# Post-norm decoder layer on 8 cores: cross queries projected in two halves by head over both token tiles, context keys split ahead of the first norm

## The chip, the cores and the metric

One Trainium2 chip, 8 cores, one program on all of them. The time is that of the device in microseconds, for the slowest core. The profile is of one execution, on its slowest core, core 5.

## What is computed

A decoder layer with layernorm behind each residual sum, on x of shape (4, 512, 512) and a context of (4, 64, 256), all float32:

```
x = layernorm(x + attn(x))           # latent attention, 16 heads
x = layernorm(x + xattn(x, ctx))     # cross attention, 16 heads of 32, 64 context keys
x = layernorm(x + ffn(x))            # 6 routed experts + 2 shared ones

def xattn(x, y):                     # heads of 32
    q = ln(x @ Wq + bq)              # per head, scale qn_w, bias qn_b
    k, v       = ln(y[:48] @ Wk + bk), y[:48] @ Wv + bv
    k_dca, v_dca = ...               # the last 16 context rows, weights of their own
    ctx = softmax(q k^T * s) v + softmax(q k_dca^T * s) v_dca
    return ctx @ Wo + bo
```

## The kernel before

Two cores share a batch row, so each core has 256 query tokens: two tiles of 128 (`QT = 2`). The program has three parts, each a block with a program for every engine: `attention_phase`, `cross_phase`, `ffn_phase`. A block ends when all its engines have ended, so no engine starts the next part before the slowest one is through. Inside a part the order of every engine is written out by hand, and semaphores (`wait_ge`) tie the engines together. Each engine works strictly in its own order.

A float32 product is made of three passes in fp32r: each operand is split into a rounded part `_hi` (a copy, mostly by ScalarE) and the rest `_lo` (a subtraction on VectorE or GpSimd), and TensorE adds hi*hi, hi*lo and lo*hi (`three`).

**The attention part** runs 16 periods, one for each head n. In a period, on ScalarE (`period`, L751 to L793), the probabilities' transposes are copied, the softmax of the next head is taken for tile 0 and tile 1 (`softmax`, L711), head values are copied (`keep_values`, L734), and weights of a coming pair of heads are rounded (`split_vo`, L702). `split_vo(j, 1)` is followed on GpSimd by `split_vo(j)` (L1120), and TensorE's `values` (L483) waits for that. Behind the 16 periods come the turned context keys: ScalarE writes `kT` and its rounded part `kT_hi` (L802, L807), VectorE the rest `kT_lo` (L1075), and GpSimd spreads each over four head masks, `kb_hi` and `kb_lo` (L1176). Beside it VectorE takes the moments of the norm from Y (`bn_stats` L1059, `bn_aggr` L1065) and normalises tile 1 (L1072), ScalarE tile 0 (L862). TensorE runs 8 matmuls that nobody reads (`fill`, L591) and then turns x1 (L603).

**The cross part.** TensorE: 4 filling matmuls (L1324), then `project_q(t)` for each token tile t: the bias rows (L1279, a 64-row operand `sel` against `rows`), 8 matmuls of 512 columns with the rounded x (L1282), 4 with its rest (L1285). Tile t has its own PSUM bank Q[t]. A query is normed by head: ScalarE squares (L1395), VectorE sums (L1464), ScalarE takes the root (L1400), VectorE inverts and multiplies (L1469, L1471). TensorE turns the result (`turn_q`, L1292), ScalarE copies it as `qT_hi` (L1406), VectorE writes `qT_lo` (L1477). There are four blocks d of four heads (128 channels). `open_scores(d)` (L1302) begins the bank of block d with the query bias, `scores(d, t)` (L1265, the line of `product`) adds the product for tile t: 3 matmuls of 256 columns. `open_output(t)` puts x1 and a bias row into Y[t] (L1318, L1319). VectorE's `shift(d)` takes the maxima and subtracts them (L1487, L1491), ScalarE's `exponential(d)` (L1412) follows, VectorE's `invert(d)` sums and inverts (L1497, L1499), GpSimd scales (`scale_probs`, L1241), TensorE turns the probabilities (`turn_probs`, L1334), ScalarE and VectorE split them (`keep_probs` L1416, `split_probs` L1505), and `attend`, `keep_heads`, `split_heads` and `output` follow (L1265, L1421, L1510). Between these, ScalarE rounds the first experts' weights in halves (`split_gu_hi`, L1600) and GpSimd takes their rest (`split_gu_first`, L1611), which waits for the second half. The part ends in 8 filling matmuls (L1324), the norm and the turned x2 (L1272).

Since tile t holds all heads of its 128 tokens, no block of scores is complete before both tiles are normed, turned and split:

```
turn_q(0)
open_scores(0); open_scores(1); open_output(0)
turn_q(1)
for t in range(QT):
    scores(0, t); scores(1, t)
open_output(1)
for d in range(2, DT): open_scores(d); scores(d, 0); scores(d, 1)
```

**The expert part** begins with 4 filling matmuls (L1773) and then the products of 8 experts (L1733, L1748).

Of the kernel before, what the change touches and what calls it, by code (L numbers as in the profile page):

```python
# [9 lines left out]
ALU = mybir.AluOpType  # L10
# [107 lines left out]
def attention_phase(nc, kept, dram):  # L118
# [7 lines left out]
    with ExitStack() as ctx:  # L126
# [480 lines left out]
        def _(act):  # L607
# [142 lines left out]
            def period(n):  # L750
# [115 lines left out]
        def _(dve):  # L866
# [189 lines left out]
            split_values(H - 1)  # L1056
            for t in range(QT):
# [16 lines left out]
            dve.wait_ge(s["kv_parts"], 3)  # L1074
            dve.tensor_tensor(kT_lo[:, :, :], kT[:, :, :], f32(kT_hi[:, :, :]), ALU.subtract).then_inc(s["k_scaled"], 1)  # L1075
# [105 lines left out]
def cross_phase(nc, kept, experts, dram):  # L1181
# [8 lines left out]
    with ExitStack() as ctx:  # L1190
# [5 lines left out]
        sq, qn = m.sb("xsq", [P, QT, D]), m.sb("xqn", [P, QT, D])  # L1196
        var, dev, inv_dev = (m.sb(n, [P, QT, XH]) for n in ("xvar", "xdev", "inv_dev"))
# [19 lines left out]
        QT_OUT, PT, C, X = V, Q, V, SC  # L1217

# [42 lines left out]
        def _(pe):  # L1261
# [13 lines left out]
            def project_q(t):  # L1275

                tokens = slice(t * P, (t + 1) * P)
                pe.wait_ge(kept["xT_hi_ready"], t + 1)
                pe.matmul(Q[t][:, :], sel[:, 0, :], rows[:, :], start=True, stop=False)  # L1279
                for k in range(DT):  # L1280
                    for w in (wq_hi, wq_lo):
                        pe.matmul(Q[t][:, :], xT_hi[:, k, tokens], w[:, k, :], start=False, stop=False)  # L1282
                pe.wait_ge(kept["xT_ready"], t + 1)
                for k in range(DT):
                    mm = pe.matmul(Q[t][:, :], xT_lo[:, k, tokens], wq_hi[:, k, :], start=False, stop=k == DT - 1)  # L1285
                mm.then_inc(s["q_done"], 1)
# [18 lines left out]
            def scores(d, t):  # L1305
                pe.wait_ge(s["qT_lo"], t + 1)
# [84 lines left out]
        def _(act):  # L1391
            def square(t):

                act.wait_ge(s["q_done"], t + 1)
                act.activation(sq[:, t, :], Q[t][:, :], ACT.Square).then_inc(s["squared"], 1)  # L1395

            def root(t):

                act.wait_ge(s["var_done"], t + 1)
                act.activation(dev[:, t, :], var[:, t, :], ACT.Sqrt, bias=eps[:, 0:1], scale=1.0)\  # L1400
# [760 lines left out]
```

## Time and profile before

| | us |
|---|---|
| median of 3 runs | 278.05 (277.89 to 278.18) |
| the profiled execution | 276.79 |
| its span, core 5 | 275.0 |
| spans of the 8 cores | 272.8 to 275.0 |
| TensorE busy | 248.1 (90%) |
| VectorE, ScalarE, GpSimd busy | 196.4, 161.3, 152.0 |
| granted TensorE clock, mean by core | 0.972 to 0.988 |

The span runs from the first to the last instruction of a core. The last line is the share of TensorE's full clock that the chip granted; a matmul of 512 columns starts 0.23 us after the one ahead of it at the full clock and 0.43 us at half. An engine's busy share is a mean over parts with different limits, so each part is read by itself: the timeline shows every instruction with its start and length, and in square brackets how long its engine stood idle ahead of it and what ended that.

### The profile page before, as it was taken

How to read it: one execution, taken by the hardware profiler on the slowest of the kernel's cores; microseconds unless marked ns; L12 is line 12 of the kernel's file. 1: busy time of each engine (PE TensorE's matmuls, PEld its weight loads, DVE VectorE, ACT ScalarE, POOL GpSimd, SP SyncE). 2: the span in 40 equal slices, each digit the busy share in tenths (PEclk: the TensorE clock that was granted, in tenths of full speed). 3: DMA queues.
4: the chain of work that ended last, by engine and by line, in shares of the span. 5: the costliest groups of instructions: out<-in, count | busy, mean ns of one | idle time of the engine just before them, and what ended most of it. 6: DMA issues, size and time to landing. Idle time of an engine off the chain costs nothing. (4 is left out here: it accounts for less than half of the span.)

```text
span 275.0 us, 4313 instructions; the slowest of 8 cores (272.8 to 275.0 us)
## 1 busy us (share of the span) xinstructions
PE 248.1 (90%) x1475; PEld 208.1 (76%) x1475; DVE 196.4 (71%) x389; ACT 161.3 (59%) x317; POOL 152.0 (55%) x123
## 2 busy tenths in 40 slices
PE   7997768999999999999998869878899999999992
PEld 7996646688587877787877647657779999999991
DVE  2368677749568898989997454498575999785734
ACT  3288677857559677677867431642765745542442
POOL 3046569557183856957597147046242699863420
PEclk9999799999999999999999997997999999999999
DMA  5999331504028020303000408500029457452002
GB/s 122 277 307 286 133 97 50 161 6 161 0 65 249 23 95 12 106 5 113 0 1 0 155 15 259 192 4 0 0 44 284 161 165 231 140 155 76 4 1 76
DMA packets 15634, 29.10 MB, mean 106 GB/s; under 512 B 2582, under 2 KB 5206, under 8 KB 15612
## 3 DMA queue, kind: packets, MB, share of 16 engines
q1 hardware_dynamic: 15532, 28.69, 34.0%
q8 instruction: 12, 0.20, 0.3%
q0 software_dynamic: 80, 0.13, 0.2%
q14 instruction: 10, 0.08, 0.1%
HBM read 26.85 MB, written 0.52 MB: 100 GB/s over the span
## 5 line engine op out<-in xcount | busy, mean ns | idle before, releaser
L1611 POOL TENSOR_TENSOR gu_lo<-gu_raw,gu_hi 128x512 fp32r<-128x512 f32 (+1 forms) x24 | 31.3, 1328 | 5.9 <-ACT gu_hi L1600 5.9
L1120 POOL TENSOR_TENSOR wvo_lo<-wvo_raw,wvo_hi 128x1280 fp32r<-128x1280 f32 x8 | 23.5, 2937 | 13.0 <-ACT wvo_hi L702 13.0
L713 ACT ACTIVATE X<-X,neg_max 128x512 f32<-128x512 f32 x32 | 21.1, 659 | 15.4 <-DVE neg_max L937 14.6
L1733 PE MATMUL GU<-xT_hi,gu_hi 128*128 128x256 f32 x112 | 28.2, 284 | 0.0
L1733 PE MATMUL GU<-xT_hi,gu_lo 128*128 128x256 f32 x112 | 28.0, 282 | 0.0
L954 DVE TENSOR_TENSOR pT_lo<-TR,pT_hi 128x512 fp32r<-128x512 f32 x32 | 21.8, 682 | 5.0 <-ACT pT_hi L720 4.7
L949 DVE TENSOR_SCALAR probs<-X,inv 128x512 f32<-128x512 f32 x32 | 24.0, 751 | 1.1
L937 DVE TENSOR_REDUCE neg_max<-X 128x1 f32<-128x512 f32 x32 | 21.7, 679 | 2.3 <-PE X L441 2.3
L458 PE MATMUL TR<-ident,probs 128*128 128x128 f32 x128 | 19.5, 275 | 3.8 <-DVE probs L949 2.1
L1733 PEld LDWEIGHTS GU<-xT_hi,gu_hi 128*128 128x128 f32 x112 | 21.4, 191 | 0.7 <-ACT xT_hi L93 0.4
L1733 PEld LDWEIGHTS GU<-xT_hi,gu_lo 128*128 128x128 f32 x112 | 21.4, 191 | 0.3
L472 PE MATMUL M<-pT_hi,c_hi 128*128 128x256 f32 x64 | 19.2, 300 | 2.1 <-DVE pT_lo L954 2.1
L2001 POOL TENSOR_TENSOR fh_lo<-h,fh_hi 128x256 fp32r<-128x256 f32 x12 | 9.8, 818 | 20.4 <-DVE fh_hi L1885 20.4
L458 PEld LDWEIGHTS TR<-ident,probs 128*128 128x128 f32 x128 | 15.0, 140 | 7.5 <-DVE probs L949 3.3
L720 ACT ACTIVATE pT_hi<-TR 128x512 fp32r<-128x512 f32 x32 | 18.4, 597 | 3.7 <-PE TR L458 3.5
L1828 ACT ACTIVATE silu<-GU,bias 128x256 f32<-128x256 f32 x16 | 7.5, 474 | 21.5 <-PE GU L1733 21.5
L1115 POOL TENSOR_TENSOR wqk_lo<-wqk_raw,wqk_hi 128x640 fp32r<-128x640 f32 x8 | 12.5, 1562 | 13.6 <-ACT wqk_hi L709 13.6
L250 POOL TENSOR_TENSOR q_lo<-q_rot,q_hi 128x512 fp32r<-128x512 f32 x7 | 8.9, 1277 | 17.4 <-ACT q_hi L679 17.4
L441 PE MATMUL X<-k_hi,q_hi 128*128 128x512 f32 x32 | 15.7, 491 | 2.7 <-DVE q_lo L897 1.7
L472 PE MATMUL M<-pT_lo,c_hi 128*128 128x256 f32 x64 | 18.0, 282 | 0.0
L472 PE MATMUL M<-pT_hi,c_lo 128*128 128x256 f32 x64 | 18.0, 282 | 0.0
L1733 PE MATMUL GU<-xT_lo,gu_hi 128*128 128x256 f32 x112 | 18.0, 283 | 0.0
(388 smaller groups left out, 790.2 us busy)
## 6 DMA issues: line engine op xcount, KB each, us to landing
gu_raw<-in_wgu_dram SPq DMA_DIRECT2D x6, 1024.0 KB, 7.1
wvo_raw<-in_wvo_dram SPq DMA_DIRECT2D x8, 640.0 KB, 4.5
dn_raw<-in_wdn_dram SPq DMA_DIRECT2D x6, 512.0 KB, 6.4
wqk_raw<-in_wqk_dram SPq DMA_DIRECT2D x8, 320.0 KB, 7.4
stage<-in_xwkv_dram SPq DMA_DIRECT2D x1, 1024.0 KB, 10.8
stage<-in_xwq_dram SPq DMA_DIRECT2D x1, 1024.0 KB, 7.5
stage<-in_xwo_dram SPq DMA_DIRECT2D x1, 1024.0 KB, 5.0
gu_raw<-in_wsu_dram SPq DMA_DIRECT2D x2, 512.0 KB, 4.6
```

The source lines that it names most:

```text
L441: mm = pe.matmul(S[t][:, :], lhsT, rhs, start=i == 0, stop=i == 2)
L458: mm = pe.transpose(TR[t][:, k * P:(k + 1) * P], probs[:, t, k * P:(k + 1) * P], ident[:, :])
L472: mm = pe.matmul(latent, lhsT, rhs, start=k == 0 and i == 0, stop=k == TT - 1 and i == 2)
L713: act.activation(S[t][:, :], S[t][:, :], ACT.Exp, bias=neg_max[:, n % 2, t:t + 1], scale=1.0, accum_out=total[:, n % 2, t:t + 1]).then_inc ...
L720: act.activation(pT_hi[:, :, t * P:(t + 1) * P], TR[t][:, :].rearrange("p (k q) -> p k q", k=TT), ACT.Copy).then_inc(s["pT_hi_kept"], 1)
L937: dve.tensor_reduce(neg_max[:, n % 2, t:t + 1], S[t][:, :], AX.X, ALU.max, negate=True)\
L949: dve.tensor_scalar(probs[:, t, :], S[t][:, :], inv[:, n % 2, t:t + 1], None, ALU.mult)\
L954: dve.tensor_tensor(pT_lo[:, :, t * P:(t + 1) * P], TR[t][:, :].rearrange("p (k q) -> p k q", k=TT), f32(pT_hi[:, :, t * P:(t + 1) * P]), ...
L1115: pool.tensor_tensor(wqk_lo[:, j % 2, :], wqk_raw[:, j % 2, :], f32(wqk_hi[:, j % 2, :]), ALU.subtract)\
L1120: pool.tensor_tensor(wvo_lo[:, j % 2, :], wvo_raw[:, j % 2, :], f32(wvo_hi[:, j % 2, :]), ALU.subtract)\
L1611: op = pool.tensor_tensor(gu_lo[:, k % 2, d, 0:width(k)], gu_raw[:, k % 2, d, 0:width(k)], f32(gu_hi[:, k % 2, d, 0:width(k)]), ALU.subtract)
L1733: mm = pe.matmul(GU[k % 2 * HT + a][:, u * NQ:(u + 1) * NQ], lhsT, rhs, start=i == 0, stop=i == len(steps) - 1)
```

## The change

- In `project_q`, a product now covers half of the channels (8 heads, two blocks d) for both token tiles, instead of all channels for one tile. Bank Q[g] holds channels g of tile 0 and of tile 1. Its matmuls are 16 + 8 of 256 columns instead of 8 + 4 of 512. The bias rows don't wait for x any more.
- The square, the root, the norm, the turn and the two copies take a half g where they took a tile t.
- `scores(d, t)` waits for the half that holds d, and TensorE's order has the scores of blocks 0 and 1 ahead of the second turn.
- `open_output(t)` moves behind `turn_probs(t)`.
- ScalarE takes `exponential(0)` ahead of the first half of expert 0's weights, the second half behind `exponential(2)`, `exponential(3)` ahead of `keep_heads(0)`. VectorE takes `split_q(0)` ahead of the second norm, `split_q(1)` behind the shifts of blocks 0 and 1, and `invert(2)` and `invert(3)` one step sooner. GpSimd scales block 1 ahead of the first weights.
- In the attention part `kT_lo` is written ahead of the norm on VectorE, and in each even period `softmax(n + 1, 1)` goes ahead of `split_vo(j - 2, 1)` on ScalarE.

The diff:

```diff
--- before.py
+++ after.py
@@ -769,10 +769,10 @@
                     act.wait_ge(s["kv_done"], i + 1)
                     act.activation((k_sel, v_sel)[i][:, :], QK[:, :], ACT.Copy).then_inc(s["kv_kept"], 1)
                 keep_values(n - 1)
+                if n + 1 < H:
+                    softmax(n + 1, 1)
                 if n % 2 == 0 and 0 < j - 2:
                     split_vo(j - 2, 1)
-                if n + 1 < H:
-                    softmax(n + 1, 1)
                 if n % 2 == 0 and j < PAIRS:
                     keep_q(j)
                 if n > 1 and n % 2 == 1 and j < PAIRS:
@@ -1054,6 +1054,8 @@
             for n in range(H):
                 period(n)
             split_values(H - 1)
+            dve.wait_ge(s["kv_parts"], 3)
+            dve.tensor_tensor(kT_lo[:, :, :], kT[:, :, :], f32(kT_hi[:, :, :]), ALU.subtract).then_inc(s["k_scaled"], 1)
             for t in range(QT):
                 dve.wait_ge(s["y_done"], QT * (H - 1) + t + 1)
                 dve.bn_stats(bn[:, t, :], Y[t][:, :]).then_inc(s["moments"], 1)
@@ -1071,8 +1073,6 @@
             dve.wait_ge(s["moments"], 2 * QT + 3)
             dve.tensor_scalar(x1[:, 1, :], Y[1][:, :], mv[:, 1, 0:1], rs[:, 1:2], ALU.subtract, ALU.mult)\
                .then_inc(kept["x1_last"], 1)
-            dve.wait_ge(s["kv_parts"], 3)
-            dve.tensor_tensor(kT_lo[:, :, :], kT[:, :, :], f32(kT_hi[:, :, :]), ALU.subtract).then_inc(s["k_scaled"], 1)
 
         @block.gpsimd
         def _(pool):
...
@@ -1272,24 +1273,31 @@
                     mm = pe.transpose(X[t][:, d * P:(d + 1) * P], x2[:, t, d * P:(d + 1) * P], ident[:, :])
                 mm.then_inc(kept["x_turned"], 1)
 
-            def project_q(t):
-
-                tokens = slice(t * P, (t + 1) * P)
-                pe.wait_ge(kept["xT_hi_ready"], t + 1)
-                pe.matmul(Q[t][:, :], sel[:, 0, :], rows[:, :], start=True, stop=False)
-                for k in range(DT):
-                    for w in (wq_hi, wq_lo):
-                        pe.matmul(Q[t][:, :], xT_hi[:, k, tokens], w[:, k, :], start=False, stop=False)
-                pe.wait_ge(kept["xT_ready"], t + 1)
-                for k in range(DT):
-                    mm = pe.matmul(Q[t][:, :], xT_lo[:, k, tokens], wq_hi[:, k, :], start=False, stop=k == DT - 1)
+            def project_q(g):
+
+                cols = slice(g * HALF_D, (g + 1) * HALF_D)
+                pe.matmul(Q[g][:, :], sel[:, 0, :], rows[:, cols].unsqueeze(1).to_broadcast([2 * LOW, QT, HALF_D]),
+                          start=True, stop=False)
+                for t in range(QT):
+                    pe.wait_ge(kept["xT_hi_ready"], t + 1)
+                    for k in range(DT):
+                        for w in (wq_hi, wq_lo):
+                            pe.matmul(Q[g][:, t * HALF_D:(t + 1) * HALF_D], xT_hi[:, k, t * P:(t + 1) * P],
+                                      w[:, k, cols], start=False, stop=False)
+                for t in range(QT):
+                    pe.wait_ge(kept["xT_ready"], t + 1)
+                    for k in range(DT):
+                        mm = pe.matmul(Q[g][:, t * HALF_D:(t + 1) * HALF_D], xT_lo[:, k, t * P:(t + 1) * P],
+                                       wq_hi[:, k, cols], start=False, stop=t == QT - 1 and k == DT - 1)
                 mm.then_inc(s["q_done"], 1)
 
-            def turn_q(t):
-
-                pe.wait_ge(s["normed"], t + 1)
-                for d in range(DT):
-                    mm = pe.transpose(QT_OUT[t][:, d * P:(d + 1) * P], qn[:, t, d * P:(d + 1) * P], ident[:, :])
+            def turn_q(g):
+
+                pe.wait_ge(s["normed"], g + 1)
+                for i in range(2):
+                    for t in range(QT):
+                        mm = pe.transpose(QT_OUT[g][:, i * NQ + t * P:i * NQ + (t + 1) * P],
+                                          qn[:, g, t * HALF_D + i * P:t * HALF_D + (i + 1) * P], ident[:, :])
                 mm.then_inc(s["turned_q"], 1)
 
             def open_scores(d):
@@ -1303,7 +1311,7 @@
                               .to_broadcast([P, QT, HEADS * KEYS]), start=i == 0, stop=False)
 
             def scores(d, t):
-                pe.wait_ge(s["qT_lo"], t + 1)
+                pe.wait_ge(s["qT_lo"], d // 2 + 1)
                 tokens = slice(t * P, (t + 1) * P)
                 mm = product(scores_bank(d, t), [((qT_hi[:, d, tokens], qT_lo[:, d, tokens]),
                                                   (kb_hi[:, d, :, :].rearrange("p h k -> p (h k)"),
@@ -1359,21 +1367,21 @@
             project_q(0)
             project_q(1)
             turn_q(0)
-            open_scores(0)
-            open_scores(1)
-            open_output(0)
+            for d in range(2):
+                open_scores(d)
+            for d in range(2):
+                for t in range(QT):
+                    scores(d, t)
             turn_q(1)
-            for t in range(QT):
-                scores(0, t)
-                scores(1, t)
-            open_output(1)
             for d in range(2, DT):
                 open_scores(d)
                 for t in range(QT):
                     scores(d, t)
             turn_probs(0)
+            open_output(0)
+            attend(0)
             turn_probs(1)
-            attend(0)
+            open_output(1)
             attend(1)
             output(0)
             turn_probs(2)
@@ -1389,21 +1397,21 @@
 
         @block.scalar
         def _(act):
...
-            def keep_q(t):
-
-                act.wait_ge(s["turned_q"], t + 1)
-                act.activation(qT_hi[:, :, t * P:(t + 1) * P], QT_OUT[t][:, :].rearrange("p (d q) -> p d q", q=P),
+            def keep_q(g):
+
+                act.wait_ge(s["turned_q"], g + 1)
+                act.activation(qT_hi[:, 2 * g:2 * g + 2, :], QT_OUT[g][:, :].rearrange("p (d q) -> p d q", q=NQ),
                                ACT.Copy, scale=ln_wb[:, 0, 0:1]).then_inc(s["qT_hi"], 1)
 
             def exponential(d):
@@ -1430,15 +1438,15 @@
 
             act.activation(warm[:, 0:1], eps[:, 0:1], ACT.Exp)
             keep_q(1)
+            exponential(0)
             experts["split_gu_hi"](act, 0, 0)
-            exponential(0)
-            experts["split_gu_hi"](act, 0, 1)
             exponential(1)
             keep_probs(0)
             exponential(2)
+            experts["split_gu_hi"](act, 0, 1)
             keep_probs(1)
+            exponential(3)
             keep_heads(0)
-            exponential(3)
             keep_heads(1)
             keep_probs(2)
 
@@ -1459,23 +1467,23 @@
 
         @block.vector
         def _(dve):
...
-            def split_q(t):
-                tokens = slice(t * P, (t + 1) * P)
-                dve.wait_ge(s["qT_hi"], t + 1)
-                dve.scalar_tensor_tensor(out=qT_lo[:, :, tokens], in0=QT_OUT[t][:, :].rearrange("p (d q) -> p d q", q=P),
-                                         scalar=ln_wb[:, 0, 0:1], in1=f32(qT_hi[:, :, tokens]), op0=ALU.mult,
+            def split_q(g):
+                own = slice(2 * g, 2 * g + 2)
+                dve.wait_ge(s["qT_hi"], g + 1)
+                dve.scalar_tensor_tensor(out=qT_lo[:, own, :], in0=QT_OUT[g][:, :].rearrange("p (d q) -> p d q", q=NQ),
+                                         scalar=ln_wb[:, 0, 0:1], in1=f32(qT_hi[:, own, :]), op0=ALU.mult,
                                          op1=ALU.subtract).then_inc(s["qT_lo"], 1)
 
             def split_wo(k):
@@ -1519,21 +1527,21 @@
             variance(0)
             normalise_q(0)
             variance(1)
+            split_q(0)
             normalise_q(1)
-            split_q(0)
-            split_q(1)
             shift(0)
             shift(1)
+            split_q(1)
             invert(0)
             shift(2)
             invert(1)
             split_probs(0)
             shift(3)
+            invert(2)
             split_probs(1)
             split_heads(0)
-            invert(2)
+            invert(3)
             split_heads(1)
-            invert(3)
             split_probs(2)
             split_probs(3)
             split_heads(2)
@@ -1565,10 +1573,10 @@
                 pool.wait_ge(s["wo_hi"], k // 2 + 1)
                 pool.tensor_tensor(wo_lo[:, k:k + 2, :], wo_raw[:, k:k + 2, :], f32(wo_hi[:, k:k + 2, :]),
                                    ALU.subtract).then_inc(s["wo_lo"], 1)
-            for d in range(DT - 1):
-                scale_probs(pool, d, slice(0, QT), "scaled")
-                experts["split_gu_first"](pool, 0, (d,))
-            scale_probs(pool, DT - 1, slice(1, QT), "scaled")
+            for d in range(DT):
+                scale_probs(pool, d, slice(0 if d < DT - 1 else 1, QT), "scaled")
+                if d:
+                    experts["split_gu_first"](pool, 0, (d - 1,))
             experts["split_gu_first"](pool, 1)
 
 def expert_weights(nc, ctx):
```

How the rows move, at two places. The first is VectorE at the end of the attention part (`xkT_lo` is `kT_lo`, `bn` the moments, `x` the normed x1). Before:

```order
L964 TENSOR_TENSOR o_lo<-TR,o_hi 128x256
L1059 BN_STATS bn<-Y 128x6
L1065 BN_AGGR mv<-bn 128x2
L1059 BN_STATS bn<-Y 128x6
L1063 RECIPROCAL rs<-sd 128x1
L1065 BN_AGGR mv<-bn 128x2
L1068 TENSOR_SCALAR shift<-mv,rs 128x1
L1070 RECIPROCAL rs<-sd 128x1
L1072 TENSOR_SCALAR x<-Y,mv,rs 128x512
L1075 TENSOR_TENSOR xkT_lo<-kT,xkT_hi 128x256
```

With the change:

```order
L964 TENSOR_TENSOR o_lo<-TR,o_hi 128x256
L1058 TENSOR_TENSOR xkT_lo<-kT,xkT_hi 128x256
L1061 BN_STATS bn<-Y 128x6
L1067 BN_AGGR mv<-bn 128x2
L1061 BN_STATS bn<-Y 128x6
```

The subtraction stood behind the whole norm and stands ahead of it now.

The second is VectorE in the cross part, from the first variance on (`xvar` the variances, `xqn` the normed queries, `xqT_lo` their rest after the turn, `mx` the maxima of the scores, `sm` the sums of the exponentials). Before:

```order
L1464 TENSOR_REDUCE xvar<-xsq 128x16
L1469 RECIPROCAL inv_dev<-xdev 128x16
L1471 TENSOR_TENSOR xqn<-xQ,inv_dev 128x512
L1464 TENSOR_REDUCE xvar<-xsq 128x16
L1469 RECIPROCAL inv_dev<-xdev 128x16
L1471 TENSOR_TENSOR xqn<-xQ,inv_dev 128x512
L1477 SCALAR_TENSOR_TENSOR xqT_lo<-xV,xln_wb,xqT_hi 128x4x128 x2
L1487 TENSOR_REDUCE mx<-X 128x8 x2
```

With the change:

```order
L1472 TENSOR_REDUCE xvar<-xsq 128x16
L1485 SCALAR_TENSOR_TENSOR xqT_lo<-xV,xln_wb,xqT_hi 128x512
L1477 RECIPROCAL inv_dev<-xdev 128x16
L1479 TENSOR_TENSOR xqn<-xQ,inv_dev 128x512
L1495 TENSOR_REDUCE mx<-X 128x8 x2
...
L1499 TENSOR_TENSOR ex<-X,mx 128x8x16
L1485 SCALAR_TENSOR_TENSOR xqT_lo<-xV,xln_wb,xqT_hi 128x512
L1505 TENSOR_REDUCE sm<-ex 128x8 x2
```

The first rest of the turned queries goes ahead of the second norm, and the second one behind the shifts of blocks 0 and 1, so that these shifts no longer stand behind both.

## Rows read from the trace of the kernel before

**Rows 1.** The chain of waits from its start: start us, length us, what.
```profile
203.11 1.16 PE GU L1773 x4
...
260.58 2.88 PE GU L1733 x24
```

**Rows 2.** Timeline, end of the attention part (start us, length us, engine, line, operation).
```profile
156.76 0.42 ACT L807 ACTIVATE xkT_hi<-kT 128x256 fp32r<-128x256 f32 x1
157.26 1.89 POOL L1176 TENSOR_TENSOR kb_hi<-xkT_hi,head_mask 128x1024 fp32r<-128x1024 f32 x1 [5.60 <-ACT xkT_hi L807]
157.54 0.70 DVE L1059 BATCH_NORM_STATS2 bn<-Y 128x6 f32<-128x512 f32 x1 [1.05 <-PE Y L493]
160.31 1.09 PE L603 MATMUL X<-ident,x 128*128 128x128 f32 x8 [0.29 <-ACT x L862]
160.55 0.41 DVE L1075 TENSOR_TENSOR xkT_lo<-kT,xkT_hi 128x256 fp32r<-128x256 f32 x1
161.04 1.89 POOL L1176 TENSOR_TENSOR kb_lo<-xkT_lo,head_mask 128x1024 fp32r<-128x1024 f32 x1 [1.89 <-DVE xkT_lo L1075]
163.38 1.17 PE L1324 MATMUL xQ<-xwq_hi 128*128 128x512 f32 x4 [1.99 <-PEq L126]
```

**Rows 3.** Timeline, end of the cross part, the next boundary between parts.
```profile
198.27 3.99 POOL L1611 TENSOR_TENSOR gu_lo<-gu_raw,gu_hi 128x512 fp32r<-128x512 f32 x3 [5.48 <-ACT gu_hi L1600]
199.42 2.00 PE L1324 MATMUL xQ<-xwq_hi 128*128 128x512 f32 x8
201.69 1.09 PE L1272 MATMUL X<-ident,x 128*128 128x128 f32 x8 [0.27 <-ACT x L1457]
```

**Rows 4.** Windows, core 5: length, busy PE, PEld, DVE, ACT, POOL; PEclk; DMA; GB/s.
```profile
166.00:167.00 1.00, 1.00 (x3) 0.77 (x3) 0.51 (x1) 0.00 (x0) 1.00 (x1) 0.50 1.04 389
190.00:192.00 2.00, 2.00 (x7) 1.51 (x6) 1.76 (x5) 0.14 (x1) 2.00 (x4) 0.54 0.00 0
203.00:205.00 2.00, 1.89 (x10) 1.45 (x11) 1.28 (x3) 1.91 (x3) 0.00 (x0) 1.00 0.48 83
```

**Rows 5.** Timeline, TensorE around the two query products.
```profile
164.48 0.77 PE L1279 MATMUL xQ<-rows,sel 64*128 64x512 f32 x1
169.42 0.50 PE L1279 MATMUL xQ<-rows,sel 64*128 64x512 f32 x1
172.71 0.60 PE L1292 MATMUL xV<-ident,xqn 128*128 128x128 f32 x4
```

**Rows 6.** Timeline, cross part: queries, scores and the first probabilities.
```profile
169.59 0.60 ACT L1395 ACTIVATE xsq<-xQ 128x512 f32<-128x512 f32 x1 [5.13 <-PE xQ L1285]
171.57 0.69 DVE L1471 TENSOR_TENSOR xqn<-xQ,inv_dev 128x512 f32<-128x512 f32 x1
173.40 0.68 ACT L1406 ACTIVATE xqT_hi<-xV,xln_wb 128x512 fp32r<-128x512 f32 x1
177.32 0.75 DVE L1477 SCALAR_TENSOR_TENSOR xqT_lo<-xV,xln_wb,xqT_hi 128x512 fp32r<-128x512 f32 x1 [1.08 <-ACT xqT_hi L1406]
178.78 0.75 DVE L1487 TENSOR_REDUCE mx<-X 128x8 f32<-128x384 f32 x2 [0.71 <-PE X L1265]
183.78 0.66 PE L1334 MATMUL xQ<-ident,ex 128*128 128x128 f32 x4 [0.39 <-POOL ex L1241]
```

**Rows 7.** Timeline, the last even head of the attention part.
```profile
147.30 0.65 ACT L713 ACTIVATE X<-X,neg_max 128x512 f32<-128x512 f32 x1
147.48 2.93 POOL L1120 TENSOR_TENSOR wvo_lo<-wvo_raw,wvo_hi 128x1280 fp32r<-128x1280 f32 x1 [1.96 <-ACT wvo_hi L702]
150.99 0.28 PE L483 MATMUL TR<-ol_hi,wvo_hi 128*128 128x256 f32 x1
```

**Rows 8.** Timeline, VectorE beside GpSimd and alone.
```profile
109.57 1.58 POOL L1115 TENSOR_TENSOR wqk_lo<-wqk_raw,wqk_hi 128x640 fp32r<-128x640 f32 x1
110.07 1.63 DVE L1018 SCALAR_TENSOR_TENSOR stage<-mean,stage 128x512 f32<-128x512 f32 x1
137.53 0.90 DVE L1018 SCALAR_TENSOR_TENSOR stage<-mean,stage 128x512 f32<-128x512 f32 x1
```

More of the change, by code:

```diff
@@ L1195, in cross_phase @@
         warm = m.sb("xwarm", [P, 2])
-        sq, qn = m.sb("xsq", [P, QT, D]), m.sb("xqn", [P, QT, D])
-        var, dev, inv_dev = (m.sb(n, [P, QT, XH]) for n in ("xvar", "xdev", "inv_dev"))
+        sq, qn = m.sb("xsq", [P, 2, D]), m.sb("xqn", [P, 2, D])
+        var, dev, inv_dev = (m.sb(n, [P, 2, XH]) for n in ("xvar", "xdev", "inv_dev"))
         qT_hi, qT_lo = m.split("xqT", [P, DT, NQ])
@@ L1217, in cross_phase @@
         QT_OUT, PT, C, X = V, Q, V, SC
+        HALF_D = D // 2
         s = {n: m.sem("x_" + n) for n in (
@@ L1391, in _, with square, root @@
         def _(act):
[L1392 to L1400, printed above, removed]
+            def square(g):
+                act.wait_ge(s["q_done"], g + 1)
+                act.activation(sq[:, g, :], Q[g][:, :], ACT.Square).then_inc(s["squared"], 1)
+            def root(g):
+                act.wait_ge(s["var_done"], g + 1)
+                act.activation(dev[:, g, :], var[:, g, :], ACT.Sqrt, bias=eps[:, 0:1], scale=1.0)\
                    .then_inc(s["rooted"], 1)
-            def keep_q(t):
-                act.wait_ge(s["turned_q"], t + 1)
-                act.activation(qT_hi[:, :, t * P:(t + 1) * P], QT_OUT[t][:, :].rearrange("p (d q) -> p d q", q=P),
+            def keep_q(g):
+                act.wait_ge(s["turned_q"], g + 1)
+                act.activation(qT_hi[:, 2 * g:2 * g + 2, :], QT_OUT[g][:, :].rearrange("p (d q) -> p d q", q=NQ),
                                ACT.Copy, scale=ln_wb[:, 0, 0:1]).then_inc(s["qT_hi"], 1)
@@ L1461, in _, with variance, normalise_q @@
         def _(dve):
-            def variance(t):
-                dve.wait_ge(s["squared"], t + 1)
-                dve.tensor_reduce(var[:, t, :], heads_of(sq[:, t, :]), AX.X, ALU.add).then_inc(s["var_done"], 1)
-            def normalise_q(t):
-                dve.wait_ge(s["rooted"], t + 1)
-                dve.reciprocal(inv_dev[:, t, :], dev[:, t, :]).then_inc(s["inverted"], 1)
-                dve.wait_ge(s["inverted"], t + 1)
-                dve.tensor_tensor(heads_of(qn[:, t, :]), heads_of(Q[t][:, :]), wide(inv_dev[:, t, :], HD), ALU.mult)\
-                   .then_inc(s["normed"], 1)
-            def split_q(t):
-                tokens = slice(t * P, (t + 1) * P)
-                dve.wait_ge(s["qT_hi"], t + 1)
-                dve.scalar_tensor_tensor(out=qT_lo[:, :, tokens], in0=QT_OUT[t][:, :].rearrange("p (d q) -> p d q", q=P),
-                                         scalar=ln_wb[:, 0, 0:1], in1=f32(qT_hi[:, :, tokens]), op0=ALU.mult,
+            def variance(g):
+                dve.wait_ge(s["squared"], g + 1)
+                dve.tensor_reduce(var[:, g, :], heads_of(sq[:, g, :]), AX.X, ALU.add).then_inc(s["var_done"], 1)
+            def normalise_q(g):
+                dve.wait_ge(s["rooted"], g + 1)
+                dve.reciprocal(inv_dev[:, g, :], dev[:, g, :]).then_inc(s["inverted"], 1)
+                dve.wait_ge(s["inverted"], g + 1)
+                dve.tensor_tensor(heads_of(qn[:, g, :]), heads_of(Q[g][:, :]), wide(inv_dev[:, g, :], HD), ALU.mult)\
+                   .then_inc(s["normed"], 1)
+            def split_q(g):
[3 more added lines that the diff above has]
+                                         scalar=ln_wb[:, 0, 0:1], in1=f32(qT_hi[:, own, :]), op0=ALU.mult,
                                          op1=ALU.subtract).then_inc(s["qT_lo"], 1)
```

## The prediction

> **What bounds the kernel now.** First the chain of waits, since it says where a shorter stretch is worth anything. It reads TensorE alone from 203.11 us to 263.46 [rows 1]: the expert part stands on TensorE, and what starts it sooner ends it sooner. So I ask what sets 203.11, and go back with the timeline. The cross part ends in filling matmuls at 199.42 and turned tiles that end at 201.69 + 1.09 = 202.78 [rows 3]; the next part starts 203.11 - 202.78 = 0.33 later [rows 1, 3]. GpSimd had ended at 198.27 + 3.99 = 202.26, 0.5 ahead of TensorE.
>
> One boundary back it is another engine. TensorE ends at 160.31 + 1.09 = 161.40, but the cross part's first matmul starts at 163.38 [rows 2]. The last to end is GpSimd: `kb_lo` runs from 161.04 to 162.93, 0.45 ahead of that matmul, and it starts when VectorE has written `kT_lo` at 160.55 to 160.96, behind the norm, though its input stood ready at 156.76 + 0.42 = 157.18.
>
> In the cross part the granted clock is 0.50, the lower level of 1.2 GHz, in 166 to 167, and near it in 190 to 192, but 1.00 (2.4 GHz) behind the next boundary [rows 4]. TensorE had stood still for two microseconds ahead of the first spell. So the first of two equal products takes 169.42 - 164.48 = 4.94 and the second 172.71 - 169.42 = 3.29 [rows 5]. Between the products and the first turned probabilities the part is a chain through all engines: square 169.59, normed 171.57, turned and copied, the second rest of the queries at 177.32, the first maxima at 178.78, TensorE's turn of the probabilities at 183.78 [rows 6].
>
> **The change part by part.**
>
> *Keys ahead of the norm.* One VectorE instruction of 0.41 moves from 160.55 to 157.2 [rows 2]. On VectorE it stands where the engine was free until 157.54, so the norm behind it is held up by under 0.1; TensorE waits for the norm. GpSimd then runs `kb_hi` (1.89) and `kb_lo` (1.89) in a row. Both VectorE's subtraction and `kb_hi` are released by the same copy at 157.18. With VectorE first and `kb_hi` stretched by its 0.41, GpSimd ends at 157.2 + 0.41 + 2 x 1.89 = 161.4, and TensorE's first matmul comes at 161.4 + 0.45 = 161.85. Gain 163.38 - 161.85 = **1.5**. TensorE's own end, 161.40 + 0.33 = 161.73, is next. If GpSimd is first the gain is a loss of 0.25, the other bound, worked out below.
> The two engines beside each other: an instruction of VectorE that takes 0.90 alone at 137.53 began at 110.07 while GpSimd ran until 109.57 + 1.58 = 111.15, and ended at 111.70 [rows 8]. It stood behind GpSimd's. The Trainium skill (SBUF — State Buffer, "Who interferes with whom") says that a VectorE instruction with two SBUF inputs and a GpSimd instruction that reads SBUF exclude each other, and that the one that comes first keeps the port for its whole length. This rule speaks against the change, since `kT_lo` and `kb_hi` are such a pair: by it the sum is the one below or the rival's 2.55, as the one or the other starts first; the trace agrees that they exclude each other.
>
> *The first product at the full clock.* With the boundary 1.5 sooner TensorE stands still for some 0.45 instead of 2.0. At the next boundary it stood still for 0.33 and the clock stayed at 1.00 [rows 1, 3, 4]. By that row the first product takes 3.3: gain 4.94 - 3.29 = **1.65**. Bounds: 0 if the clock falls all the same, 1.65 if it stays; I take the upper one, since the next boundary is the nearer case.
>
> *Queries in halves.* 24 matmuls of 256 columns take 2.88 in the expert part [rows 1]: 0.12 each. A half has 24 of them and 0.4 for the bias rows: 3.3, as long as a tile had. So the products cost the same, though there are 24 more matmuls. From the start of the fill, F = 0: half 0 is done at 4.5, half 1 at 7.9. Square to normed takes 171.57 + 0.69 - 169.59 = 2.67 [rows 6]: normed at 7.3; turned when half 1 is through, 8.5; copied (0.68) 9.2; rest (0.75), behind the second variance, 10.0. TensorE then has the scores of blocks 0 and 1 for both tiles, 12 x 0.12, and VectorE can take the first maxima 0.7 + 0.2 into them, at 11.0. Before they came at 178.78 - 163.38 = 15.4, or 13.75 less the clock's 1.65: 2.8 sooner. What it costs: the second norm waits for one rest ahead of it (0.45), and `split_q(1)` (0.66 start to start) now lies behind the shifts of blocks 0 and 1 and ahead of `invert(0)`. On VectorE: shifts 11.0 to 13.7, `split_q(1)` to 14.35, `invert(0)` to 15.3, GpSimd's scaling (1.2) to 16.55. TensorE's scores of blocks 2 and 3 (twice three matmuls of 512 and six of 256, 1.4 each) start at 14.4, when `qT_lo` is there, waiting a microsecond for it, and end at 16.6. So the probabilities are turned at 16.6. Before it was 183.78 - 163.38 - 1.65 = 18.75. Gain **2.15**, both ends being 0 (the halves only trade places) and 2.8.
> Moved with it: `open_output` (1.4 each) filled waits on TensorE before and fills the wait for the probabilities' rest now, so nothing; the first experts' weights go behind `exponential(2)`, and GpSimd's first piece of their rest behind the scaling of block 1: it waits for the second half of the weights on ScalarE, and block 2's scaling is queued behind it, but by my walk it is through at 20.7 when block 2's sums come at 20.9. From the turned probabilities to the filling matmuls it took 199.42 - 183.78 = 15.64 before, and my walk through the new order gives 14.7 at the full clock. The second half-speed spell explains the difference of 0.95. A spell may come again, since TensorE still waits several times, so I count half of it: **0.5**. GpSimd's weights for expert 1 follow the last `keep_heads` as before and keep their 0.5 of slack at the end.
>
> *Softmax ahead of the weights* (7 even heads). In the last, ScalarE's exponential at 147.30 [rows 7] starts some 0.63 sooner, but the weights' rest on GpSimd, 147.48 + 2.93 = 150.41, comes 0.66 later, at 151.07, and TensorE's `values` at 150.99 would then be ready for it 0.4 sooner and wait: a new wait in the place of the old. I take **0.15**, with bounds -0.1 and 0.45. In the other six TensorE didn't wait for either. The reload of these weights on SP's queue is held up by the same 0.7, and they are used a period later.
>
> The cross part's own loads on SP's queue start 1.5 sooner with the boundary; nothing of them is on the path.
>
> Sum: 1.5 + 1.65 + 2.15 + 0.5 + 0.15 = 5.95. The profiled execution, 276.79, would be 270.84. It lay 1.26 under the median of the runs shown, 278.05, and against that the forecast is 278.05 - 5.95 = **272.1**.
>
> **The rivals.**
>
> *GpSimd goes first.* Both wait for one semaphore. If `kb_hi` has the port from 157.26 to 159.15, `kT_lo` ends, as there, 0.55 or less behind it, and the moments at 157.54 come at 159.4. The norm and the turned x1 end 1.9 later, at 163.3, and the first matmul at 163.6, 0.25 later than before; TensorE has stood still as long as before and the clock falls again. Left are -0.25 + 0 + 2.15 + 0.5 + 0.15 = 2.55: **275.5**. For it: such pairs do stand behind each other. Against: VectorE and ScalarE pass work in some 0.04, ScalarE to GpSimd took 157.26 - 157.18 = 0.08. Chance 0.2.
>
> *The clock falls among the scores.* TensorE waits about a microsecond for the second half of the queries, and more around it. A spell like that at 190 costs 0.95, and the 0.5 isn't gained: 5.95 - 1.45 = 4.5, **273.6**. Against: ahead of the first spell TensorE stood still for two microseconds in one piece, and by my walk no wait here is as long. Chance 0.17.
>
> *The halves don't do what they say*: the first maxima come sooner and the first turned probabilities don't, since TensorE's scores of blocks 2 and 3 stand in the way. 5.95 - 2.15 = 3.8: **274.3**. Chance 0.09.
>
> *Slower: the narrow matmuls.* The products have 48 matmuls of 256 columns where 24 of 512 were, each with weights of its own to load. If these loads don't hide, a matmul takes its whole 0.28, the length of one record of this shape [rows 7], instead of 0.12: 48 x 0.16 = 7.7, against 5.95 of gain: **279.8**. It decides from 0.12 + 5.95 / 48 = 0.24 per matmul on. Against it: the expert part runs this shape, with a new weight each time, at 0.12 [rows 1]. Chance 0.04.
>
> **How the numbers follow.** Forecast 0.5, rivals 0.2, 0.17, 0.09 and 0.04. The range starts where all of the second spell is gained and the softmax gives its upper bound, 272.1 - 0.5 - 0.3 = 271.3, less 0.2 for a walk of thirty steps, 271.1, and reaches to the port's rival, 275.6. Within 0.2% is about what a measurement of this kernel can tell from no change; all cases but the last are faster by more: faster 0.95, same 0.01, slower 0.04.
>
> **What would show it.** Right: GpSimd's two spreads in one row, the gap on TensorE at the boundary some 0.45, granted clock 1.00 through both products, each 3.3 long, matmuls of 256 columns 0.12 apart, the first turned probabilities 16.6 behind the first filling matmul, the filling matmuls at the end 31.3 behind it. Wrong: `kT_lo` recorded at over 1.5 long, a granted clock of 0.5 in the products or among the scores, TensorE idle behind `invert(0)`, or a longer attention part.

## The result, and the profile after

| | us |
|---|---|
| changed kernel, median of 4 runs | 274.03 (273.77 to 274.35) |
| kernel before, same chip, 4 runs | 277.97 (277.12 to 278.18) |
| ratio | 0.986, 95% interval 0.9843 to 0.9877 |
| profiled execution, and its span (core 2) | 274.35, 272.5 |
| spans of the 8 cores | 268.8 to 272.5 |

Faster by 3.94 us, where 5.95 were forecast. Times and intervals here and below are of the executions in which no die ran slow. The slowest core of the profiled execution is core 2 this time. Core 2 is slow early on: its line of the granted clock has two slices of 0.7 in the first 50 us (row 2 of the page, 40 slices of the span, in tenths of full speed), and what it loses there is lost before the stretches that I compare:

```profile
PEclk9999797999999999999999999999999999999999
```

The first row maximum of head 5 comes at 71.81 us on core 2 and at 68.17 to 70.30 on the others. Before it came at 68.59 to 70.59. So I compare core 5 with core 5, stretch by stretch, each from a mark to a mark, and not by absolute times. Core 5's whole span fell by 5.9 (275.0 to 269.1), but 1.9 of this lies ahead of head 5 (70.25 before, 68.36 after), where cores of one kernel differ by as much; I count it for nothing.

**The boundary and the cross part.** The timeline of the changed kernel, core 5, at the end of the attention part, against [rows 2]:

```profile
157.03 0.43 DVE L1058 TENSOR_TENSOR xkT_lo<-kT,xkT_hi 128x256 fp32r<-128x256 f32 x1 [0.73 <-ACT xkT_hi L807]
157.07 2.14 POOL L1176 TENSOR_TENSOR kb_hi<-xkT_hi,head_mask 128x1024 fp32r<-128x1024 f32 x1 [5.00 <-ACT xkT_hi L807]
...
159.17 1.89 POOL L1176 TENSOR_TENSOR kb_lo<-xkT_lo,head_mask 128x1024 fp32r<-128x1024 f32 x1
...
160.13 1.09 PE L603 MATMUL X<-ident,x 128*128 128x128 f32 x8 [0.31 <-ACT x L862]
161.56 1.16 PE L1332 MATMUL xQ<-xwq_hi 128*128 128x512 f32 x4 [0.33 <-PEq L126]
```

VectorE went first, by 0.04 (0.04 or 0.05 on all eight cores), and took 0.43; GpSimd's `kb_hi` was stretched to 2.14, and `kb_lo` followed in a row and ended at 161.06. TensorE's turn ended last, at 161.22, and the gap ahead of the first matmul was 0.33 where the forecast had 0.45 behind GpSimd. And the cross part, against [rows 3, 5, 6]:

```profile
162.65 0.49 PE L1279 MATMUL xQ<-rows,sel 64*128 64x512 f32 x1
166.13 0.50 PE L1279 MATMUL xQ<-rows,sel 64*128 64x512 f32 x1
...
169.52 0.60 PE L1299 MATMUL xV<-ident,xqn 128*128 128x128 f32 x4
...
172.77 0.76 DVE L1495 TENSOR_REDUCE mx<-X 128x8 f32<-128x384 f32 x2 [0.18 <-PE X L1266]
...
176.22 0.38 PE L1266 MATMUL X<-kb_hi,xqT_hi 128*128 128x256 f32 x1 [1.02 <-DVE xqT_lo L1485]
176.44 0.28 PE L1266 MATMUL X<-kb_lo,xqT_hi 128*128 128x256 f32 x1
176.56 0.28 PE L1266 MATMUL X<-kb_hi,xqT_lo 128*128 128x256 f32 x1
...
178.43 0.66 PE L1342 MATMUL xQ<-ident,ex 128*128 128x128 f32 x4
...
193.37 2.00 PE L1332 MATMUL xQ<-xwq_hi 128*128 128x512 f32 x8
...
197.06 1.16 PE L1781 MATMUL GU<-gu_hi 128*128 128x512 f32 x4 [0.32 <-PEq L1190]
```

The products take 3.48 and 3.39. Matmuls of 256 columns start 0.12 apart. From the first filling matmul the first maxima come at 11.21 (11.0 in the forecast), TensorE's wait of 1.02 for the second half ends at 14.66 (14.4), the probabilities are turned at 16.87 (16.6), and the filling matmuls at the end come at 31.81 (31.3). The windows of core 5 have the granted clock at 1.00 throughout, in the products and where the second spell was [rows 4]:

```profile
162.60:166.10 3.50, 3.50 (x26) 3.11 (x25) 2.08 (x6) 0.03 (x1) 1.94 (x1) 1.00 0.93 288
166.10:169.60 3.50, 3.50 (x27) 3.23 (x27) 1.63 (x3) 0.91 (x2) 3.20 (x2) 1.00 0.53 182
190.00:192.00 2.00, 2.00 (x13) 1.74 (x13) 0.81 (x5) 1.19 (x2) 0.00 (x0) 1.00 0.00 0
```

**The attention part is where the rest went.** The marks are the first row maximum of head 5 and that of head 15 (line 937, tile 0). Timeline of the kernel before, VectorE, core 5:

```profile
70.25 0.68 DVE L937 TENSOR_REDUCE neg_max<-X 128x1 f32<-128x512 f32 x1
...
144.25 0.68 DVE L937 TENSOR_REDUCE neg_max<-X 128x1 f32<-128x512 f32 x1
```

The changed kernel, the same marks:

```profile
68.36 0.68 DVE L937 TENSOR_REDUCE neg_max<-X 128x1 f32<-128x512 f32 x1
...
144.01 0.68 DVE L937 TENSOR_REDUCE neg_max<-X 128x1 f32<-128x512 f32 x1
```

74.00 became 75.65. It is the same on every core: 74.0 on all eight before, 75.6 or 75.7 on all eight after. TensorE's waits in the attention part of the changed kernel (line waited for: us in total, times, longest):

```profile
PE TR L483 <- DVE pT_lo L954: 2.8, 4, 1.3
PE Y L493 <- DVE o_lo L964: 1.0, 1, 1.0
PE TR L458 <- DVE o_lo L964: 0.9, 5, 0.2
PE M L472 <- DVE pT_lo L954: 0.7, 2, 0.5
PE TR L483 <- POOL wvo_lo L1120: 0.6, 1, 0.6
PE TR L458 <- DVE probs L949: 0.2, 1, 0.2
```

In the kernel before, two of these lines were:

```profile
PE TR L483 <- DVE pT_lo L954: 1.4, 4, 0.4
...
PE TR L458 <- DVE probs L949: 0.9, 1, 0.9
```

The last even head is as foreseen in kind: the wait for `probs` went (0.9 to 0.2) and one on `wvo_lo` came (0.6). The growth is in the wait for `pT_lo`, 1.4 to 2.8, in even periods ahead of it. The longest, on all three engines:

```profile
94.30 1.58 POOL L1115 TENSOR_TENSOR wqk_lo<-wqk_raw,wqk_hi 128x640 fp32r<-128x640 f32 x1
...
94.47 1.96 DVE L1018 SCALAR_TENSOR_TENSOR stage<-mean,stage 128x512 f32<-128x512 f32 x1
...
95.84 1.73 POOL L238 TENSOR_TENSOR q_cos<-q_raw,tab 128x512 f32<-128x512 f32 x1
96.36 0.68 DVE L954 TENSOR_TENSOR pT_lo<-TR,pT_hi 128x512 fp32r<-128x512 f32 x1
...
97.18 0.36 PE L483 MATMUL TR<-ol_hi,wvo_hi 128*128 128x256 f32 x1 [1.30 <-DVE pT_lo L954]
```

VectorE's subtraction of the means (line 1018) is caught behind GpSimd's `wqk_lo`, ends 0.55 behind its end (95.88 to 96.43), and `pT_lo`, queued behind it on VectorE, makes TensorE wait 1.30. It is the pair of [rows 8]. The five subtractions took 1.08, 1.03, 1.63, 1.02 and 0.90 before, and take 1.76, 1.96, 1.02, 0.72 and 1.97 now. Each of the ten began while an instruction of GpSimd ran and ended 0.54 to 0.56 behind its end, so none of them ran alone; what the swap changed is when they begin beside it. That holds for the row of 0.90 too, which [rows 8] and the forecast call VectorE alone. GpSimd in the kernel before, ending at 137.87 where the subtraction ends at 138.43:

```profile
134.94 2.93 POOL L1120 TENSOR_TENSOR wvo_lo<-wvo_raw,wvo_hi 128x1280 fp32r<-128x1280 f32 x1 [0.97 <-ACT wvo_hi L702]
```

### The profile page after: what moved, and what is told of

Its sections match the earlier page's. It is cut to its first block and busy times, and to the rows that moved or that the text cites. A ratio compares the mean times of both kernels' runs of the same rounds, so it can differ in the third digit from the quotient of the medians.

```text
span 272.5 us, 4361 instructions; the slowest of 8 cores (268.8 to 272.5 us)
## 1 busy us (share of the span) xinstructions
PE 246.9 (91%) x1499; PEld 207.3 (76%) x1499; DVE 198.4 (73%) x389; ACT 161.2 (59%) x317; POOL 153.0 (56%) x123
```

## The experiments

Theory A: the swap on ScalarE makes GpSimd's rests some 0.7 later, and so they meet VectorE's subtractions. Rivals: B, only the new wait on `wvo_lo` costs; C, the swap costs nothing and the early spells of the slowest core are the shortfall; D, VectorE simply has too much work there, whatever its operands. "Stretch" below is head 5 to head 15, on core 5. Each kernel was timed against the kernel before, which was at 277.8 or 277.9. In e5 and e6 the subtraction is left out, so their results are not the layer's; the other eight compute it.

| kernel | us | ratio to before, 95% interval | stretch |
|---|---|---|---|
| e1, changed, without the swap | 272.36 | 0.9806 (0.9777 to 0.9835) | 74.0 |
| e2, before, with the swap | 279.27 | 1.0052 (1.0032 to 1.0072) | 75.6 |
| e3, before, with the keys moved | 275.03 | 0.9911 (0.9886 to 0.9937) | 74.0 |
| e4, before, with the cross part changed | 275.42 | 0.992 (0.9898 to 0.9942) | 74.0 |
| e5, changed, one-input stand-in | 269.09 | 0.9694 (0.9669 to 0.9719) | 71.6 |
| e6, e1, one-input stand-in | 269.77 | 0.9713 (0.9683 to 0.9743) | 71.7 |
| e7, e1, sums early | 270.27 | 0.9744 (0.9716 to 0.9772) | 72.7 |
| e8, changed, sums early | 270.35 | 0.9743 (0.9717 to 0.977) | 72.6 |
| e9, e1, subtraction on GpSimd | 268.38 | 0.9667 (0.9641 to 0.9694) | 70.6 |
| e10, changed, subtraction on GpSimd | 267.77 | 0.9656 (0.963 to 0.9683) | 70.4 |

**e1 and e2: the swap undone, and alone.** e1 against the changed kernel (e2 is the same lines the other way, on the kernel before):

```
+                if n % 2 == 0 and 0 < j - 2:
+                    split_vo(j - 2, 1)
                 if n + 1 < H:
                     softmax(n + 1, 1)
-                if n % 2 == 0 and 0 < j - 2:
-                    split_vo(j - 2, 1)
```

> The changed kernel with ScalarE's order in the attention part as before (second tile's softmax behind the values' weights). Theory A, the shared port: the swap moves GpSimd's subtractions (wvo_lo, wqk_lo) by about 0.7 us onto VectorE's mean subtractions of line 1018, which then take 1.8 to 2.0 us in three of five periods where before it was 1.6 in one, and TensorE waits for pT_lo; undoing it gives back 1.7 to 1.9: 272.2 us, with only one line-1018 row over 1.3 us. Theory B, only the new wait of the values' product on wvo_lo (0.6 us in one period): 273.4 us. Theory C, the swap costs nothing, and the shortfall is spells of the lower clock in the attention part of the slowest core: 274.0 us.

> The kernel before with only the swap of ScalarE's order. Theory A (port): 1.7 to 1.9 us slower than before, 279.8 us, with three line-1018 rows near 1.9 us. Theory B (only the new wait on wvo_lo): 0.6 slower, 278.6 us. Theory C (swap harmless): 278.0 us.

e1 is 1.67 faster than the changed kernel, and the two intervals against the kernel before don't meet. The stretch is back at 74.0. e2 is 1.4 slower than before and has the 75.6. The swap costs 1.7 in the one setting and 1.4 in the other, and 1.6 or 1.7 of the stretch, which rules C out. B gave 0.6, so the wait on `wvo_lo` is at most a part; and e1's first product of the queries lies 18.58 behind the first maximum of head 15, the changed kernel's 18.64: what the last even head costs with the swap is 0.06 net. The subtractions on `stage` in e1, by line (min, median and max in ns, first and last start):

```profile
L1018 DVE SCALAR_TENSOR_TENSOR stage<-mean,stage x4: 899/1045/1642, 95.9 to 137.8; 128x512 f32<-128x512 f32 x4
```

and in the changed kernel:

```profile
L1018 DVE SCALAR_TENSOR_TENSOR stage<-mean,stage x4: 722/1493/1965, 94.5 to 136.2; 128x512 f32<-128x512 f32 x4
```

**e3 and e4: the two other parts, each alone.** In e3 the one instruction of `kT_lo` stands ahead of the norm; e4 has all of the cross part's diff, and neither that move nor the swap.

> The kernel before with only kT_lo ahead of the norm. The prediction's first two terms, 1.5 for the boundary and 1.65 for a first product of the queries at the full clock, give 3.15 us less: 274.9 us, with the two products of the queries about 3.3 us each at a granted clock of 1.00. If the clock falls at the first product all the same, only the boundary is won: 276.5 us.

> The kernel before with only the cross part changed (queries in halves and the orders behind them), kT_lo behind the norm and ScalarE's attention order as before. The prediction's term for the halves alone is 2.15; TensorE's gap ahead of the first fill stays 1.9 us, so the clock is expected to fall in the first product as before (windows behind the first fill near 0.5), and the half-speed term of 0.5 is uncertain: 275.4 to 275.9 us. If the halves are worth no more than the sum without the clock told (narrow products slower), 277 us or over.

2.9 and 2.5 us: together 5.4, where e1, with both, has 5.5. They add up. e4 shows what the clock costs: TensorE's gap of 1.98 us ahead of the first filling matmul is left in place, and the clock fell on seven cores and not on core 1. (In the kernel before it also fell on seven, and not on core 3.) Timeline and windows of e4, core 1:

```profile
164.49 0.49 PE L1279 MATMUL xQ<-rows,sel 64*128 64x512 f32 x1
167.97 0.50 PE L1279 MATMUL xQ<-rows,sel 64*128 64x512 f32 x1
...
167.00:168.00 1.00, 1.00 (x10) 0.87 (x8) 0.00 (x0) 0.00 (x0) 1.00 (x1) 1.00 0.89 322
```

and core 5:

```profile
166.00 0.79 PE L1279 MATMUL xQ<-rows,sel 64*128 64x512 f32 x1
170.94 0.50 PE L1279 MATMUL xQ<-rows,sel 64*128 64x512 f32 x1
...
167.00:168.00 1.00, 1.00 (x6) 1.00 (x7) 1.00 (x2) 0.00 (x0) 0.50 (x1) 0.50 0.80 63
```

The same product takes 3.48 and 4.94: the fall costs 1.46 here. And e3 tells what removed the second spell. Windows of e3, core 5:

```profile
163.00:166.00 3.00, 3.00 (x14) 2.19 (x13) 1.65 (x5) 0.00 (x0) 1.88 (x1) 1.00 0.62 122
...
186.00:188.00 2.00, 2.00 (x9) 1.71 (x8) 1.55 (x5) 0.42 (x2) 1.00 (x2) 0.50 0.00 0
```

With the keys moved the products are at the full clock (1.00) and the later spell is still there, on all eight cores, where the kernel before has it on five; in e4 and in the changed kernel it is on none. So the cross part's new order removes it, and not the boundary.

**e5 and e6: the same length on VectorE with one input.** The edit, with the old call shortened to `...`; operands of fewer than 128 partitions keep it:

```
+                if heads.shape[0] == P:
+                    dve.tensor_reduce(means, heads, AX.X, ALU.add).then_inc(done, 1)
+                else:
+                    dve.scalar_tensor_tensor(...)
```

> The changed kernel, in which VectorE's subtraction of the means (line 1018, five 128x512 ones in the attention part, 0.72 us each where nothing is in its way) is left out and a second sum of the same operand (0.68 us, one input from the State Buffer) stands in its place; so the context keys and the query weights are not centred. As long on VectorE, but with one input from the State Buffer. Theory A (the two-input form and GpSimd stand in each other's way): none of the five takes over 0.8 us, the waits of TensorE on pT_lo fall from 2.8 us to under 1.0, and with the swap the kernel is at 271.4 to 272.2 us; only the 0.6 us wait on wvo_lo stays. Rival theory D (VectorE is late with pT_lo in these periods because of the amount of its work, whatever its operands): the five take as long as before or VectorE's work is late all the same, 273.5 to 274.0 us.

> The same with ScalarE's order as before. Theory A: the swap's price of 1.66 us shrinks to 0 to 0.6, and this kernel too is faster than its own with the subtractions (272.4), by up to the 1.2 us of waits on pT_lo: 271.2 to 271.6 us. Theory D: 272.4 us, and the swap still costs 1.5 or more.

Both are well below what I expected. Timeline of e5, core 5, where 1.96 stood in the changed kernel:

```profile
95.18 1.57 POOL L1118 TENSOR_TENSOR wqk_lo<-wqk_raw,wqk_hi 128x640 fp32r<-128x640 f32 x1
...
95.34 0.69 DVE L1019 TENSOR_REDUCE mean<-stage 128x16 f32<-128x512 f32 x1
...
96.72 1.28 POOL L238 TENSOR_TENSOR q_cos<-q_raw,tab 128x512 f32<-128x512 f32 x1
```

It lies wholly beside GpSimd's instruction and takes its 0.69; `q_cos` is back from 1.73 to 1.28. With it the swap costs nothing: stretches of 71.6 and 71.7. That falls to A and against D, since VectorE's amount of work is the same. What I had not expected is the size: even without the swap the pair costs 74.0 - 71.7 = 2.3, where TensorE's listed waits on `pT_lo` were 1.3 + 0.6 in all. The kernel before had been paying that all along. The 0.72 that the expectation gives for a subtraction with nothing in its way is not that: it was the shortest of the ten, and began 0.17 ahead of the end of a `wvo_lo`. By the Trainium skill (SBUF — State Buffer, "Who interferes with whom") a VectorE instruction with at most one SBUF input, outside its two-port modes, doesn't contend with GpSimd; these rows agree, with 0.69 beside 1.57. The stand-in also writes less than the subtraction (128x16 for 128x512), but the write isn't what is held up: in the changed kernel's rows above `pT_lo`, which reads one operand from PSUM (`TR`) and one from SBUF (`pT_hi`) and writes 128x512, takes 0.68 in the middle of GpSimd's `q_cos`.

**e7 and e8: the sums early, so that the subtraction stands ready sooner.** The sum (line 1016) goes ahead of `split_latent(n)`, and the subtraction stays. Part of the edit; that of `k_sel` moves likewise:

```
+                if 0 <= c < DT and not odd:
+                    dve.wait_ge(s["stage_loaded"], 32)
+                    sums(heads_of(stage[:, c, :]), mean[:, 0:XH], s["centred"])
                 split_latent(n)
```

> The changed kernel with ScalarE's order as before, and VectorE's sums for the means (0.68 us) moved ahead of the split of the latent, into the 0.71 us in which VectorE waited for ScalarE there. The subtraction then stands waiting when GpSimd's wvo_lo ends, and goes before wqk_lo. Theory A: each takes until about 0.55 us behind wvo_lo's end and none runs into wqk_lo; the 1.2 us of waits on pT_lo mostly go: 271.4 us. Rival: the sums delay the latent's split (0.68 of work in a gap of 0.71) and with it TensorE's values, and nothing is won: 272.4 us or a little over.

> The changed kernel (with the swap) and the sums early. Theory A: the three subtractions that took 1.8 to 2.0 us behind wqk_lo go ahead of it and end 0.55 us behind wvo_lo: 272.4 to 273.0 us, of which 0.6 is the new wait on wvo_lo. Theory D: 274 us.

Both come out better than expected, 270.27 and 270.35, with stretches of 72.7 and 72.6: the swap costs nothing here either. But my mechanism was half right. In e8 all five subtractions end 0.55 or 0.56 behind `wvo_lo`, as expected, and hold up what GpSimd has next; in e7 three of them don't. Timeline of e7, core 5, GpSimd and VectorE:

```profile
79.38 1.56 POOL L1125 TENSOR_TENSOR wqk_lo<-wqk_raw,wqk_hi 128x640 fp32r<-128x640 f32 x1
...
79.71 1.79 DVE L1028 SCALAR_TENSOR_TENSOR k_sel<-mean,k_sel 128x512 f32<-128x512 f32 x1
```

Here the subtraction was not ready when `wvo_lo` ended, and was caught behind `wqk_lo` all the same, ending 0.56 behind it (80.94 to 81.50). Three of the five in e7 take 1.5 or more. What is won there, I take it, is that VectorE's 0.68 of summing stands in its idle time and no longer just ahead of the subtraction; that alone wasn't tried.

**e9 and e10: the subtraction on GpSimd**, in odd periods behind its turning of the queries, with the sums early as in e7 and scaled by a small VectorE instruction (part of the edit):

```
+            def centre(heads, before):
+                pool.wait_ge(s["centred"], before + 1)
+                pool.tensor_tensor(heads, heads, mean[:, 0:XH].unsqueeze(2).to_broadcast(list(heads.shape)),
+                                   ALU.subtract).then_inc(s["centred"], 1)
...
+                if 0 <= c < DT and not odd:
+                    centre(heads_of(stage[:, c, :]), 4 + 2 * c)
```

> The changed kernel with ScalarE's order as before and the five subtractions of the means moved from VectorE to GpSimd, in the odd periods behind its turning of the queries (five more 128x512 subtractions there, 1.29 us each by its neighbours, in a pause of 2.0 us before q_lo in the period read). VectorE keeps the sums, early, and a small scaling of them. VectorE then has no instruction of the two-input form in these places. Theory A: no pT_lo waits for a subtraction, the attention part is at least as short as with the one-input stand-in, and VectorE has 5 x 0.7 us less work: 269.4 us, at most 269.9. Rival: GpSimd becomes late with q_lo or wvo_lo (its busy share is 66% here and grows by 6.5 us in 70), and the scores or values wait for it: 270.3 us or over, no better than the early sums alone.

> The same with the swap. Theory A: the swap costs nothing where no two-input subtraction stands on VectorE, as between the two one-input kernels (269.09 and 269.87 us): within 0.6 us of the other kernel of this pair, 269.0 to 269.9 us. Rival: GpSimd, now later by 0.7 us in each even period, is late with q_lo or wvo_lo: a us or more slower than its pair.

268.38 and 267.77. GpSimd isn't late. Its timeline in e10, core 5, has the subtraction and, behind it, `q_lo`, which still waits 1.24 for ScalarE:

```profile
98.41 1.05 POOL L1135 TENSOR_TENSOR stage<-stage,mean 128x512 f32<-128x512 f32 x1
100.70 1.30 POOL L250 TENSOR_TENSOR q_lo<-q_rot,q_hi 128x512 fp32r<-128x512 f32 x1 [1.24 <-ACT q_hi L679]
```

The stretches, 70.6 and 70.4, are the shortest of all. e10 is the changed kernel with the sums early and the subtraction moved, 6.3 us below it by the medians (5.7 by the two ratios to the kernel before), with nothing left out, and both beat the kernel before and the changed one. Both came out below their expectations, by 1.0 and 1.2. The medians of the pair are 0.6 apart, but the intervals overlap and the stretches differ by 0.2, so I don't count the swap as a gain there.

## Why the prediction was right and wrong

The terms, each as core 5 has it. The boundary is taken from the first maximum of head 15 to the first filling matmul (19.13 before, 17.55 after), the cross part from there to the filling matmuls at its end (36.04 and 31.81).

| term | forecast | measured |
|---|---|---|
| keys ahead of the norm | 1.5 | 1.58 |
| first product at the full clock, queries in halves, second spell | 4.3 | 4.23 |
| softmax ahead of the weights | 0.15 | -1.65 |
| the expert part, to the end of the span | 0 | -0.15 |
| sum | 5.95 | 4.01 (3.94 by the medians) |

*Keys ahead of the norm* held, and so did its choice between the two orders: VectorE went first, so the rival in which GpSimd goes first is out, and e3 alone gives 2.9 of the 3.15 for this and the next term. The choice hung on 0.04 us in the order of two starts. The walk had GpSimd last by 0.12 (161.85 against 161.73); in the trace TensorE's end, 161.22, is 0.16 behind GpSimd's.

*First product at the full clock*: the product went from 4.94 to 3.48, so 1.46 for 1.65; a half takes 3.48 and not 3.3. e4 shows the price by itself, at the same 1.46.

*Queries in halves*: from the first filling matmul to the turned probabilities 20.40 became 16.87, 3.53 for the 3.8 of both terms. Less the clock's 1.46 it is 2.07 for 2.15. The walk was 0.2 to 0.3 short from the first maxima to the turned probabilities, and 0.5 at the part's end. The rival of narrow matmuls is out, with starts 0.12 apart.

*Second half-speed spell*: it is on no core now, where it was on five of eight. From the turned probabilities to the end 15.64 became 14.94, so 0.7 where I had counted 0.5; TensorE's wait of 1.02 for the second half didn't bring the clock down, which was the rival of the clock among the scores.

*Softmax ahead of the weights* is the step that failed, at its sentence "In the other six TensorE didn't wait for either". That was read off rightly, and it was the wrong question. What I worked out was the last even head, and there the new wait takes the place of the old with a net of -0.06. In the other heads the weights' copy moves GpSimd's two rests by 0.7, and nobody waits for these; but they hold up VectorE's subtraction of the means, `pT_lo` is queued behind it, and TensorE waits for that. e1 and e2 give 1.66 and 1.4 for it, and e5 against e6 shows the cause. The row that told of it, [rows 8], was in my hands, and I took its row of 0.90 for VectorE alone, when GpSimd was in its way there as well. And I used it for `kT_lo` and `kb_hi` alone, where the change names both instructions, and not for every pair whose place in time the change moves. "A longer attention part" stood in the list of what would show the forecast wrong, with no price or cause.

So the median of 274.03 lies in the range, 1.9 over the forecast, for a reason that no rival held: all that the rivals doubted came about, and the shortfall is in the term that I had counted as settled. That it is near the rivals' 273.6 and 274.3, and that the range holds it, is luck, as the range was made wide for the port's rival at the boundary.

## What to carry to other kernels

When a change makes an instruction on GpSimd or VectorE later, list every instruction of the other engine that it now lies beside, and not only those that wait for it: an unlucky pair cost 1.4 to 1.7 us here, in a swap whose own new wait cost 0.06. Compare fixed marks of the program (the first maximum of a head, here equal on eight cores to 0.1) rather than sums of waits, since the waits showed 1.3 of the 1.65, and in e6 only a part of 2.3. And where a two-input VectorE instruction costs, ask whether it must be on VectorE: moved to GpSimd's idle time, with the sums early, it was worth 6 us with the swap kept and 4 without it, as much as the whole change or more.

## What the runs showed of the hardware

- The subtraction of 128x512 with two SBUF inputs, begun on VectorE while GpSimd's subtraction or product runs, ends 0.54 to 0.56 behind GpSimd's end, whenever it began: 96.43 against 95.88, 81.50 against 80.94, and so in all ten of the two kernels. Its record is 0.72 to 1.97 long accordingly, and no run shows it alone. GpSimd's next instruction is then held up in turn, 1.73 for 1.28.
- The same the other way about: with VectorE's `kT_lo` 0.04 ahead, GpSimd's `kb_hi` took 2.14 where it had taken 1.89.
- Taking the five subtractions off VectorE shortened the stretch by 3.4 us (74.0 to 70.6), of which 2.3 go with the one-input stand-in. The other 1.1 came with the five sums moved ahead and the five stand-ins of 0.69 gone, which weren't tried apart. TensorE's idle time, summed over the stretch, accounts for 1.5 of the 2.3; where the other 0.8 lies, the matmuls' modelled ends don't let me say, and it stays open.
- Of eight cores with the same gap of 1.98 us, seven had the granted clock fall from 1.00 to 0.50 and one did not, in the same execution (e4, and so in the kernel before with 1.98 or 1.99). What decides between them wasn't tried.
